# Moving one VectorE subtraction in the opening of a fused Mamba block and mixture of experts

## The diff under test

VectorE's last subtraction of the split, `w_up_lo` out of `w_up` and `w_up_hi` (128x1408), stood behind `make_u(0, 0)` and ahead of the first scan. It now stands right behind the subtraction for `w_gate_lo`, ahead of `make_dt(0, 0)`. No instruction is added, removed or altered, and nothing changes on the other engines' lists.

```diff
             def opening():
-                stats_x(0); weave_taps(); round_weights(); stats_x(1); rest_of_first_weights(); make_dt(0, 0)
-                add_relu(0, 0); make_u(0, 0); rest_of_last_weights(); scan(0, 0); scan(0, 1); times_c(0, 0)
+                stats_x(0); weave_taps(); round_weights(); stats_x(1); rest_of_first_weights()
+                rest_of_last_weights(); make_dt(0, 0); add_relu(0, 0); make_u(0, 0); scan(0, 0); scan(0, 1); times_c(0, 0)
                 scan(0, 2); make_dt(0, 1); scan(0, 3); times_c(0, 2); scan(0, 4); times_c(0, 3); times_c(0, 4)
```

## The program it belongs to

```python
def _L0_attn_ref(x, W_in, conv_w, conv_b, W_x, W_dt, b_dt, A_log, D, W_out):
    xi, z = jnp.split(x @ W_in, 2, axis=-1)
    xc = jax.nn.silu(causal_depthwise_conv(xi, conv_w) + conv_b)
    dt_r, Bp, Cp = jnp.split(xc @ W_x, [64, 64 + 16], axis=-1)
    dt = jax.nn.softplus(dt_r @ W_dt + b_dt)
    A = -jnp.exp(A_log)
    # per token: h = exp(dt * A) * h + dt * B * xc ; y = sum over states of h * C
    y = _selective_scan(xc, dt, A, Bp, Cp)
    return ((y + xc * D) * jax.nn.silu(z)) @ W_out

def _L0_ffn_ref(x, gate_w, wg, wu, wd, swg, swu, swd):
    # softmax router, top 2 of 8, normalised weights wdense
    eo = einsum(silu(x @ wg[e]) * (x @ wu[e]), wd[e])
    return einsum(wdense, eo) + (silu(x @ swg) * (x @ swu)) @ swd

x = x + _layernorm(_L0_attn_ref(_layernorm(x), ...))
x = x + _layernorm(_L0_ffn_ref(_layernorm(x), ...))
```

## Baseline

| | |
|---|---|
| time, median of 3 (lowest to highest) | 659.28 us (659.1 to 659.54) |
| the profiled execution: time, span | 658.61 us, 656.7 us |
| VectorE busy | 601.8 us (92%) |
| GpSimd busy | 582.3 us (89%) |
| TensorE busy | 579.8 us (88%) |
| ScalarE busy | 521.8 us (79%) |
| HBM read and written | 75.11 MB, 2.62 MB |

### One profiled run, no edit

One profiled execution on the slowest core, in us unless ns is written; L12 is line 12 of the kernel. 1 busy time (PEld: TensorE's weight loads), 2 busy tenths in 40 slices (PEclk: granted clock), 3 DMA queues, 4 the chain that ended last, 5 costly groups with the idle time before them and its releaser, 6 DMA issues. The chain is left out here.

```text
span 656.7 us, 10769 instructions
## 1 busy us (share of the span) xinstructions
PE 579.8 (88%) x3570; PEld 464.2 (71%) x3570; DVE 601.8 (92%) x1121; ACT 521.8 (79%) x803; POOL 582.3 (89%) x408
## 2 busy tenths in 40 slices
PE   7558768879998999999998999999998997899896
PEld 5335655557876886777777776787676786788896
DVE  3889999999999999999999999999999999997543
ACT  2758677899998899898998989898898978775632
POOL 1398999999999999999999999999999999996344
PEclk9769788999999899999999999999999998999998
DMA  8660372174003730166004720156003820100000
GB/s 251 267 277 20 129 299 101 68 280 186 17 5 129 268 150 17 68 225 257 17 12 153 272 114 16 69 225 257 1 4 129 315 103 0 29 5 2 17 1 16
DMA packets 28438, 78.41 MB, mean 119 GB/s; under 512 B 4160, under 2 KB 19680, under 8 KB 20192
## 3 DMA queue, kind: packets, MB, share of 16 engines
q1 hardware_dynamic: 28384, 77.74, 31.7%
HBM read 75.11 MB, written 2.62 MB: 118 GB/s over the span
## 5 line engine op out<-in xcount | busy, mean ns | idle before, releaser
L403 POOL TENSOR_TENSOR hb<-u,b_all 128x1024 f32<-128x1024 f32 x128 | 305.0, 2389 | 9.3 <-DVE u L850 5.6
L867 DVE TENSOR_TENSOR_SCAN s_ps<-s_ps,hb 128x512 f32<-128x512 f32 x184 | 222.1, 1218 | 3.3 <-POOL hb L403 2.3
L585 ACT ACTIVATE s_ps<-dt,a_neg 128x512 f32<-128x512 f32 x256 | 169.8, 685 | 37.7 <-DVE hb L874 27.9
L1193 PE MATMUL y_ps<-ident,hb 128*128 128x128 f32 x1024 | 145.0, 278 | 11.9 <-DVE hb L874 6.1
L1193 PEld LDWEIGHTS y_ps<-ident,hb 128*128 128x128 f32 x1024 | 122.4, 144 | 35.3 <-issue 11.2
L511 ACT ACT_TABLE_LOAD x111 | 142.4, 1283 | 2.7 <-PEq L1472 0.7
L417 POOL TENSOR_TENSOR act<-act,w_feat 128x512 f32<-128x512 f32 (+1 forms) x99 | 114.1, 1157 | 27.4 <-DVE act L946 15.3
L874 DVE TENSOR_TENSOR hb<-s_ps,c_all 128x512 f32<-128x512 f32 x184 | 123.4, 677 | 1.3
L638 ACT ACTIVATE silu_g<-g_ps 128x512 f32<-128x512 f32 (+3 forms) x126 | 69.4, 551 | 48.8 <-PE g_ps L1238 42.0
L946 DVE TENSOR_TENSOR act<-silu_g,u_ps 128x512 f32<-128x512 f32 (+3 forms) x126 | 77.6, 616 | 22.1 <-ACT silu_g L638 11.1
L410 POOL TENSOR_TENSOR hb<-hb,c_all 128x512 f32<-128x512 f32 x72 | 91.8, 1278 | 2.6 <-DVE hb L867 2.6
(11 more groups left out here) (173 smaller groups left out, 901.5 us busy)
## 6 DMA issues: line engine op xcount, KB each, us to landing
b_all<-bc_dram SPq DMA_DIRECT2D x32, 1024.0 KB, 6.8
c_all<-bc_dram SPq DMA_DIRECT2D x32, 1024.0 KB, 4.8
xln<-in_L_attn_x_dram SPq DMA_DIRECT2D x8, 256.0 KB, 2.9
x<-in_L_attn_x_dram SPq DMA_DIRECT2D x8, 256.0 KB, 6.2
out_dram<-y_out SPq DMA_DIRECT2D x7, 256.0 KB, 2.6
c_all<-in_L_ffn_wg_dram SPq DMA_DIRECT2D x1, 704.0 KB, 4.8
c_all<-in_L_ffn_wu_dram SPq DMA_DIRECT2D x1, 704.0 KB, 6.2
w_down<-in_L_ffn_wd_dram SPq DMA_DIRECT2D x1, 704.0 KB, 5.0
```

Source lines behind the costliest of these rows:

```text
L403: G.tensor_tensor(hb[:, n % SLOTS:n % SLOTS + 2], u[:, h].unsqueeze(1).broadcast_to([P, 2, L]), b_all[:, s:s + 2], ALU.mult).then_inc(bu_r ...
L585: A.activation(s_ps[:, n % BANKS], dt[:, h], ACT.Exp, scale=a_neg[:, h, s:s + 1]).then_inc(dA_ready, 1)
L867: V.tensor_tensor_scan(h_of, s_ps[:, n % BANKS], hb[:, n % SLOTS], 0.0, ALU.mult, ALU.add).then_inc(scan_done, 1)
L1193: last = T.matmul(y_ps[:, q], hb[:, n % SLOTS, P * q:P * q + P], ident[:], start=False, stop=(k % NS == NS - 1), is_transpose=True, skip_g ...
```

## Forecast, written ahead of the run

VectorE's chain was taken to bound the kernel: softplus, u, GpSimd's first B product, first scan. The gain of 2.30 minus 0.15, about 2.15 us, gave 657.1 us, range 656.3 to 658.4 us.

## Measured

Run time stayed within half a per cent, down by 0.35%.

The kernel after the change takes 657.17 us in the median of 9 executions (655.75 to 658.35); the kernel before took 659.54 us in 9 (658.67 to 661.45). The ratio is 0.9965, with a 95% interval of 0.9953 to 0.9976: faster by 0.35%, or about 2.3 us. The profiled execution took 657.86 us with a span of 655.8 us. Over the whole of it GpSimd was busy for 580.0 us, where it had been 582.3 us, and VectorE for 601.5 us, where it had been 601.8 us.

What follows compares the result with a forecast made beforehand.

Steps and rivals of the forecast that it cites:

- the subtraction holds the product up: GpSimd's first B product, ahead of the first scan: the subtraction beside it was claimed to add 2.30 us (4.65 against 2.35).
- the product's own first read or the transfers: Rival at GpSimd's first B product: slow from its first read of B beside transfers; only 0.2 us delay remains, 659.5 us.
- the small GpSimd product of 128x4: Earlier GpSimd product, 2.05 us, ending at 25.56 us as the w_gate_lo subtraction ended at 25.54; cited as evidence of holding up.
- the gain is not the 2.65 us of the moved work: Behind u on VectorE: first scan not simply 2.65 us earlier, having waited another 2.26 us for GpSimd's product; gain about 2.15.
- The delay of the first softplus step: VectorE's first softplus step: 2.65 us of subtraction nearly fills 2.48 us idle, so the step starts 0.1 to 0.2 us later.
- The earlier transfers of B and C: C and B quarters waiting for the last subtraction: released earlier, can only shorten later waits if the queue works in order; unsized.
- An earlier start is an earlier end: From 150 to 600 us VectorE is busy 441 of 450 us, GpSimd 436: a fixed queue, so the gain should last.

## Afterwards

### Why the prediction was right, and where its argument was too simple

The main cause: at its old place the subtraction of two SBUF inputs ran on VectorE beside GpSimd's first product of u and B and held it up, so that this product took 4.65 us instead of 2.35 us, and VectorE's first scan waited for it. Moved forward, the subtraction fills time in which VectorE waited for ScalarE anyway. The stretch from the first softplus step to the first scan went from 7.71 to 5.41 us, 2.30 us less, and the time went from 659.54 to 657.17 us, 2.37 us less. The prediction was 657.1 us, about 2.15 us less.

- **That the subtraction holds the product up**, and not the product's own first read or the transfers, was right. With the subtraction repeated at the old place, its result unused, the product took 4.66 us, the stretch was 7.71 us and the time 659.58 us, against 658.97 us of the kernel before, measured beside it. With half of it the product took 3.39 us. In all three cases (before the change, the whole and the half) the product ended 2.16 or 2.17 us behind the end of the subtraction (for the whole one 31.47 + 4.66 = 36.13 against 31.30 + 2.66 = 33.96), about its own duration alone. So it stood nearly still until VectorE had finished. An extra subtraction of 2.28 us with one input in PSUM at the same place left the product at 2.36 us and the time at 656.69 us; it was contiguous, though, where the moved one has a stride, and no run separates the stride from the second SBUF input. The Trainium skill, "SBUF — State Buffer", section "Who interferes with whom", states that a VectorE instruction with two SBUF inputs contends with a GpSimd instruction that reads SBUF, that one with at most one SBUF input outside the two-port modes does not, and that the later one of the two fully blocks. The runs agree on each of these: 4.66 us with two SBUF inputs, 2.36 us with one, and the product, which started 0.16 or 0.17 us later, was the one that waited. No run has it the other way round, with VectorE as the later one.
- **That the small GpSimd product of 128x4 was evidence of the same thing** was a good reading: it took 2.05 us, where the same instruction takes 0.20 us in the other batches, and ended within 0.02 us of the `w_gate_lo` subtraction, before the change and after it (23.69 + 2.05 = 25.74 against 23.10 + 2.63 = 25.73 us).
- **That the gain is not the 2.65 us of the moved work** was right. VectorE's own work between u and the first scan costs nothing as long as it is done when the product is: with the subtraction of 2.28 us with one PSUM input put in there, the first scan came no later (5.41 us behind the first softplus step, with and without it). The moved subtraction would have been close to that limit even without holding the product up: it ended at 33.65 us, and the product, had it taken 2.35 us from 31.16 us on, would have ended at 33.51 us.
- **The delay of the first softplus step, put at 0.1 to 0.2 us** as the subtraction's 2.65 us less the idle 2.48 us, is right in kind, but differs from one execution to the next. In the profiled execution of the kernel after, VectorE still waited 0.36 us for ScalarE at that step, so the subtraction delayed it by nothing; the step came 0.52 us later all the same, because ScalarE was 0.52 us late before the subtraction began. In the other four kernels with the subtraction moved forward VectorE did not wait there, and the step started 0.10 to 0.82 us behind the end of ScalarE's last step ahead of it, where it is 0.03 us when VectorE is waiting. So the delay was 0.07 to 0.79 us in these.
- **The earlier transfers of B and C, said to be able only to shorten later waits,** bring nothing: held back to 34.44 us, the kernel still took 657.19 us, ratio to before 0.9967.
- **"An earlier start is an earlier end", argued from GpSimd and VectorE being busy 97 and 98% of the time, failed as stated.** In the traces of before and after, VectorE's lead was 1.78 us up to 94 us, 0.88 us at 123 us, 2.17 us at 269 us and 0.93 us at 575 us. Each change lies where TensorE was at its lower clock, 1.2 GHz, for longer in one execution than in the other, just where VectorE came to wait for what hangs on it: near 110 us, 8 matmuls took 6.50 us after the change (mean granted clock 0.57 around them) against 5.18 us before (0.79), and VectorE waited 1.52 us against 0.20 us. That the median gain of 2.37 us is so near the 2.30 us of the opening is in part luck: of the experiments, the two with the same short opening took 656.69 and 657.19 us, against 658.97 us of the kernel before measured beside them, 2.28 and 1.78 us less. With half the subtraction repeated at the old place the opening was 1.28 us shorter than before the change, yet the median was 658.89 us, ratio 0.9999 (0.9989 to 1.0009): nothing of it reached the end. In the profiled execution of that kernel the clock was 0.57 in the 4 us around a wait of 1.48 us for TensorE, which had been 0.31 us before the change.
- **What stays open:** whether the opening decides where the low-clock stretches fall. The traces suggest it. From 200 to 250 us the mean clock was 0.97 in the three kernels whose opening was as long as before or 1.28 us shorter (the kernel before, the subtraction repeated whole, and by half), and 1.00 in the three in which it was about 2.3 us shorter (the kernel after, with the PSUM input, and with the transfers held back). The kernel with the whole subtraction repeated kept its distance to the one before within 0.27 to 0.34 us from the first scan to the end. Against it stands that each kernel has one trace only, and that 28 executions of the kernel before had mean clocks from 0.961 to 0.973 and times from 657.04 to 660.64 us, so that one kernel varies too.

### What to carry to other kernels

When a GpSimd instruction takes about twice its usual time, look at what VectorE runs beside it, and above all at operations with both inputs in SBUF. If GpSimd's result is what the next step waits for, put such an operation into a wait of VectorE's, or try it with an input in PSUM: here contiguous work with a PSUM input could lie beside the product and cost nothing. Look for such a loss in the durations, and not in the idle times alone: the 2.3 us lost here stood in the trace as one GpSimd instruction of 4.65 us, on an engine that counted as busy, and of all 128 products of that kernel only this one was long. And judge a gain of a few us by the stretch that was changed and by medians, not by the spans of two profiled executions; and do not take a gain in one stretch for a gain of the kernel, as 1.28 us of the opening did not reach the end here.

### What the runs showed of the hardware that was not expected

- TensorE's granted clock was at its lower level at different places in the traces of before and after, although no instruction of TensorE was changed, and one such stretch on VectorE's path moved what came behind it by 0.4 to 1.3 us. The kernel before ranged from 657.04 to 660.64 us in 28 executions on one chip, 3.6 us, which is more than the effect of the change.
- A subtraction of 128x2048 with one PSUM input, both inputs read contiguously in blocks of 512, took 2.28 us, or 1.1 ns a column. The subtraction of 128x1408 with two SBUF inputs, one read with a stride of 11, took 2.63 to 2.66 us, or 1.9 ns a column.
